# A decoder of seven stages: the next stage's first norm, the last weights and the memsets are placed elsewhere

### What is the reference?

```python
def _layernorm(x, axis=-1, eps=1e-05):
    m = jnp.mean(x, axis=axis, keepdims=True)
    v = jnp.var(x, axis=axis, keepdims=True)
    return (x - m) / jnp.sqrt(v + eps)
...
# a0, a2: causal attention of the normed rows (a2 with a linear position bias), added to x
# x0:     cross attention of the normed rows with the context, added to x
# a1:     x = norm(x), norm again with ln1_g and ln1_b, full attention, added to x
# mlp, experts: a dense MLP, a router over 8 experts and the experts' MLP, added to x
# x1:     gated cross attention, heads of 64, added to x
# swiglu: x + (silu(n @ w_gate) * (n @ w_up)) @ w_down, n = norm(x), integer weights / 127
```

### What does the change do?

Image 0's norm for x0, a1 (both of its norms), x1 and swiglu is computed on VectorE and GpSimd in the stage ahead (steps next_stats and next_apply): in a0 and a2 during the last quarter of image 6, in x0 and x1 among the units of the last image. The blocks that only cleared semaphores are gone; SyncE clears them inside the next stage, in a1 ahead of its weight loads, in x0 and mlp behind them. The integer weights of swiglu are loaded in x1, through one tile, and scaled there by GpSimd. The memsets of the attentions are on VectorE: Mx and V ahead of all steps, max_rows and all_max behind image 1's second apply. Image 1's norm in the attentions is spread among image 0's four projections. In x0 and x1 some steps have other places: rows ahead of context, statistics one unit earlier, apply behind mix (x0), out ahead of the folds and context one unit ahead of keys (x1).

```diff
 # attention
+                        if norm_twice:
+                            clear(sp, C)
...
+                    later = norms(1)
+                    share = -(-len(later) // (3 if norm_twice else 2))
+                    for k, i in enumerate(HALVES):
                         side(6 + i // 2, "qk", 0, i)
                         step("stack", 0, i)
-                    for one in norms(1):
-                        step(*one)
+                        for one in later[share * k:share * (k + 1)]:
+                            step(*one)
...
+                        if ahead and b + 2 == B:
+                            extra = [("next_stats",), ("next_rstd",), ("next_apply",)]
...
-                                if n == 1:
-                                    for i in range(4):
-                                        nc.gpsimd.memset(Mx[i][:], 0.0)
-                                    for i in range(2):
-                                        last = nc.gpsimd.memset(V[i][:, :, :, HD:32], 1.0)
...
-                                if paired and n == 4:
-                                    nc.gpsimd.memset(all_max[:], MAXS)
-                                    for i in range(2):
-                                        last = nc.gpsimd.memset(max_rows[i][:], 0.0)
...
+                                if paired and arg == (1, 1, QT - 1):
+                                    nc.vector.memset(all_max[:], MAXS)
+                                    for i in range(2):
+                                        last = nc.vector.memset(max_rows[i][:], 0.0)
...
-            if not add_experts:
-                with nc.Block() as block:
-                    @block.sync
-                    def _(sp):
-                        for name in ATTENTION_SEMS:
-                            sp.sem_clear(A[name])
 # cross_attention (x0)
+                    side("rows", 0)
                     side("context", 0)
-                    side("rows", 0)
...
-                        if b < B and t == 1 and b + 2 < B:
+                        if t == 0 and b + 2 < B:
                             step("stats", b + 2)
+                        if b == B - 1:
+                            step(("next_stats", "next_apply")[t % 2], t // 2)
...
-                                    step("apply", b + 2)
                         if t == 2 and 0 <= b - 1 < B:
                             side("mix", b - 1)
+                        if t == 2 and b + 2 < B:
+                            step("apply", b + 2)
...
+                            elif kind == "next_stats":      # GpSimd
+                                pool.wait_ge(C["ahead_stats"], n)
+                                pool.wait_ge(C["xn_ready"], B * QT)
+                                link(nc.gpsimd.tensor_scalar_add(var_eps[:], mv[:, :, 1], EPS))
+                                nc.gpsimd.tensor_tensor(out=rstd[:], in0=var_eps[:], in1=half_neg[:], op=ALU.pow)\
+                                    .then_inc(C["ahead_rstd"], 1)
...
+                            elif kind == "next_apply":      # VectorE
+                                dve.wait_ge(C["ahead_rstd"], n)
+                                dve.wait_ge(C["rows_ready"], B)
+                                for t in range(QT):
+                                    nc.vector.tensor_scalar((xn if arg[0] else first_kept)[:, t, :],
+                                                            first_kept[:, t, :] if arg[0] else x_tile(0, t),
+                                                            mv[:, t, 0:1], rstd[:, t:t + 1], ALU.subtract, ALU.mult)\
+                                        .then_inc(C["ahead_kept"], 1)
 # gated_cross_attention (x1)
+                        if b in (2, 3, 4) and t == 3:
+                            step("quant", b - 2)
+                        if b == B - 1 and t < 2:
+                            step(("next_stats", "next_apply")[t])
...
+                            elif kind == "quant":           # GpSimd
+                                pool.wait_ge(C["wi_in"], n * 16)
+                                nc.gpsimd.tensor_scalar(ff[arg[0]][:].rearrange("p k n -> p (k n)"), wi[:], 1.0 / 127.0, 1.0,
+                                                        ALU.mult, ALU.mult).then_inc(C["wi_free"], 1)
 # swiglu
-                        n = load(sp, wi[:, 0, :].rearrange("p (k n) -> p k n", k=DC), a["w_gate"].rearrange("(k p) n -> p k n", p=P))
...
-                        for i, w in enumerate((wg, wu, wd)):
-                            last = nc.vector.tensor_scalar(w[:].rearrange("p k n -> p (k n)"), wi[:, i, :], 1.0 / 127.0, None, ALU.mult)
```

More of the change, by code:

```diff
@@ L244, in load, with clear @@
             return 16
+        def clear(sp, sems):
+            for sem in sems.values():
+                sp.sem_clear(sem)
         def load_x(sp, b, sem):
@@ L325, in attention @@
                 OT = sb(st, tag + "OT", [P, 2, S])
-                kept = [sb(st, f"{tag}kept{i}", [P, QT, D]) for i in range(4)] if norm_twice else None
+                kept = [first_kept] + [sb(st, f"{tag}kept{i}", [P, QT, D]) for i in range(1, 4)] if norm_twice else None
                 Y = [sb(st, f"{tag}Y{i}", [P, QT, D]) for i in range(2)] if add_experts else None
@@ L468, in plan @@
                                     step("stack", b + 1, HALVES[kt])
-                                for one in extra[each * s_:each * (s_ + 1)]:
+                                for one in extra[each * s_:each * (s_ + 1)] if b + 2 < B else extra[s_ - 12:s_ - 11] if s_ >= 12 else ():
                                     step(*one)
@@ L604, in _ @@
                                         .then_inc(A[f"y_in{b % 2}"], 16)
+                            elif kind == "next_rstd":
+                                pool.wait_ge(A["ahead_stats"], 1)
+                                link(nc.gpsimd.tensor_scalar_add(var_eps[:], mv[:, :, 1], EPS))
+                                nc.gpsimd.tensor_tensor(out=rstd[:], in0=var_eps[:], in1=half_neg[:], op=ALU.pow)\
+                                    .then_inc(A["ahead_rstd"], 1)
+                            elif kind == "rstd" and norm_twice and arg[0] == 0:
+                                pool.sem_inc(A["rstd_ready"], 1)
                             elif kind == "rstd":
@@ L869, in link @@
                             dve.wait_ge(A["dve_link"], at["link"])
+                        for i in range(4):
+                            nc.vector.memset(Mx[i][:], 0.0)
+                        for i in range(2):
+                            last = nc.vector.memset(V[i][:, :, :, HD:32], 1.0)
+                        last.then_inc(A["ones_ready"], 1)
                         for kind, arg, n, bank in steps:
                             if kind == "max" and n == 1:
-                                dve.wait_ge(A["ones_ready"], 1)
-                            if kind == "add":
+                                dve.wait_ge(A["ones_ready"], 1 + paired)
+                            if kind == "next_stats":
+                                dve.wait_ge(A["apply_done"], B * QT)
+                                dve.wait_ge(A["x_done"], 2)
+                                for t in range(QT):
+                                    last = nc.vector.bn_stats(stats[:, t, :], x_tile(0, t))
+                                link(last)
+                                for t in range(QT):
+                                    last = nc.vector.bn_aggr(mv[:, t, :], stats[:, t, :])
+                                last.then_inc(A["ahead_stats"], 1)
+                            elif kind == "next_apply":
+                                dve.wait_ge(A["ahead_rstd"], 1)
+                                dve.wait_ge(A["rows_ready"], 2 * B)
+                                for t in range(QT):
+                                    nc.vector.tensor_scalar(xn[:, t, :], x_tile(0, t), mv[:, t, 0:1], rstd[:, t:t + 1],
+                                                            ALU.subtract, ALU.mult)
+                            elif kind in ("stats", "apply") and norm_twice and arg[0] == 0:
+                                if arg[-1] == QT - 1:
+                                    if kind == "stats":
+                                        dve.sem_inc(A["stats_ready"], 1)
+                                    else:
+                                        dve.sem_inc(A["apply_done"], QT)
+                            elif kind == "add":
                                 b, t = arg
@@ L1244, in _ @@
                                 act.wait_ge(C["rstd_ready"], n)
-                                if b:
+                                if b == 0:
+                                    act.sem_inc(C["xn_ready"], QT)
+                                else:
                                     act.wait_ge(C["rows_ready"], b)
-                                for t in range(QT):
+                                for t in range(QT if b else 0):
```

(61 more changed lines are left out.)

91 lines of the change are left out of this document (45 added, 46 removed).

### What does the profiler show before the change?

One profiled execution on the slowest core, in us unless ns is written; L12 is line 12 of the kernel. 1 busy time (PEld: TensorE's weight loads), 2 busy tenths in 40 slices (PEclk: granted clock), 3 DMA queues, 4 the chain that ended last, 5 costly groups with the idle time before them and its releaser, 6 DMA issues. The chain is left out here.

```text
span 3096.0 us, 39081 instructions
## 1 busy us (share of the span) xinstructions
PE 2753.5 (89%) x15196; PEld 1625.5 (53%) x15196; DVE 1572.3 (51%) x2571; ACT 1102.4 (36%) x1456; POOL 629.5 (20%) x809
## 2 busy tenths in 40 slices
PE   7999997885899998699989999599999799997999
PEld 3445444553233222366668888355555567675555
DVE  4667765665888888333101111277777344442322
ACT  2444443442455655312112222144444333331110
POOL 2334333333123221100400000212110122220000
PEclk8899998997999999799999999799999899998999
DMA  6325222101011111210145555443342100000000
GB/s 92 43 35 70 30 28 70 46 1 44 29 45 53 42 36 35 85 54 16 53 131 186 183 188 161 73 55 50 42 56 29 60 2 1 1 1 31 20 14 20
DMA packets 152811, 171.00 MB, mean 55 GB/s; under 512 B 25916, under 2 KB 139324, under 8 KB 152636
## 3 DMA queue, kind: packets, MB, share of 16 engines
q1 hardware_dynamic: 147672, 154.28, 21.8%
q0 software_dynamic: 4992, 14.69, 1.5%
HBM read 88.42 MB, written 25.17 MB: 37 GB/s over the span
## 5 line engine op out<-in xcount | busy, mean ns | idle before, releaser
L917 DVE TENSOR_REDUCE a1Mx<-ps 128x2 f32<-128x1024 f32 x256 | 306.4, 1211 | 45.2 <-PE ps L743 40.9
L828 ACT ACTIVATE a1Pt<-ps 128x1024 f32<-128x1024 f32 x256 | 256.6, 1022 | 161.9 <-PE ps L721 161.7
L917 DVE TENSOR_REDUCE a0Mx<-ps 128x4 f32<-128x512 f32 (+2 forms) x192 | 197.4, 1039 | 80.4 <-PE ps L703 79.0
L917 DVE TENSOR_REDUCE a2Mx<-ps 128x4 f32<-128x512 f32 (+2 forms) x192 | 197.4, 1040 | 70.3 <-PE ps L703 70.2
L828 ACT ACTIVATE a2Pt<-ps 128x1024 f32<-128x1024 f32 (+1 forms) x192 | 164.1, 880 | 104.5 <-PE ps L703 104.5
L828 ACT ACTIVATE a0Pt<-ps 128x1024 f32<-128x1024 f32 (+1 forms) x192 | 163.9, 879 | 102.6 <-PE ps L726 101.1
L2236 ACT ACTIVATE e_hT<-ps,e_b 128x256 f32<-128x256 f32 x192 | 80.5, 470 | 301.1 <-PE ps L2200 301.1
L2209 PE MATMUL ps<-e_w,e_hT 128*128 128x256 f32 x768 | 172.2, 383 | 12.2 <-ACT e_hT L2236 12.2
L703 PE MATMUL ps<-mask_q,identb 128*128 128x128 bf16 (+2 forms) x704 | 176.1, 250 | 0.0
L2200 PE MATMUL ps<-e_xsT,e_w 128*128 128x256 f32 x768 | 171.3, 382 | 3.5 <-DMA e_w<-L_ffn_W 3.5
L2209 PEld LDWEIGHTS ps<-e_w,e_hT 128*128 128x128 f32 x768 | 144.2, 190 | 36.5 <-ACT e_hT L2236 18.1
(11 more groups left out here) (300 smaller groups left out, 5095.9 us busy)
## 6 DMA issues: line engine op xcount, KB each, us to landing
e_w<-L_ffn_W SPq DMA_DIRECT2D x48, 1024.0 KB, 7.5
a0Q<-a0parts SPq DMA_DIRECT2D x64, 128.0 KB, 4.2
a0K<-a0parts SPq DMA_DIRECT2D x64, 128.0 KB, 5.8
a1Q<-a1parts SPq DMA_DIRECT2D x128, 64.0 KB, 2.6
a1K<-a1parts SPq DMA_DIRECT2D x128, 64.0 KB, 2.6
a2Q<-a2parts SPq DMA_DIRECT2D x64, 128.0 KB, 4.0
a2K<-a2parts SPq DMA_DIRECT2D x64, 128.0 KB, 5.7
sorted_rows<-x0zeros SPq DMA_DIRECT2D x8, 768.0 KB, 4.0
```

The costliest lines, as they stand in the source:

```text
L828: nc.scalar.activation(to[:, hs[0]:hs[-1] + 1, 0:w], unit_view(bank, len(hs), w), ACT.Exp, scale=1.0 / math.sqrt(HD)).then_inc(A["exp_done ...
L917: nc.vector.reduce_max(cols, unit_view(bank, len(hs), w), AX.X).then_inc(A["max_done"], 1)
```

### What were the times without the change?

| | us |
|---|---|
| median of 3 runs (3082.84 to 3088.19) | 3087.87 |
| the profiled execution's own time | 3097.77 |
| its span | 3096.0 |
| busy: PE / DVE / ACT / POOL | 2753.5 / 1572.3 / 1102.4 / 629.5 |

### What did the forecast say?

TensorE was busy 89% of the span, its idle time at stage borders lying on the path that sets the end; terms 17 + 5.5 + 9 - 6 + 7.6 + 5 + 5 + 4 - 5 gave 42 us off, so 3046 us, range 3026 to 3066.

### What happened to the run time?

The kernel now needs 1.5% less time.

The changed kernel takes 3040.5 us, median of 4 runs (3038.25 to 3049.9), against 3088.03 us for the kernel before on the same chip: a ratio of 0.985, 95% interval 0.9832 to 0.9867, so 47.5 us less. The forecast was 3046 us, 3026 to 3066.

A forecast was written before the change was run, and what follows sets the result against it.

The forecast's parts named there:

- last border, clock included: From x1 to swiglu: rows normed and weights scaled beforehand let the transpose start at once, 16 us off; clock 1 to 2.
- a1's first projection: Start of a1: the weights, in at 730.22, stay the limit; projections start near 731 instead of 736.82, 5.5 us less.
- image 1's rows in a1: In a1: image 1's norm, spread among the projections with the memset behind it, comes some 9 us nearer.
- a1's norms in x0's last image: Two statistics and an apply ahead of x0's last scores, VectorE waiting there for GpSimd in order: 6 us more.
- borders a0-x0, a1-mlp, a2-x1: Smaller gains where these stages meet: a0 to x0 2.6 us, a1 to mlp 2.6, a2 to x1 2.4.
- x0's loop: In x0: the mix copy no longer stands behind the apply; 5 us off, from 20.9 us of L1166's waits.
- x1's order: In x1: the changed order of steps was listed as a smaller term, 4 us off.
- image 1's norm spread (-5): Image 1's norm in a0 and a2 together was to save 5 us.
- norms ahead and memsets (+5): Given back: norms taken ahead in a0, a2 and x1, and the VectorE memsets, 5 us more.
- The border of a2 and x1: Where a2 meets x1: a smaller term, 2.4 us off.
- The strongest way to be slower: VectorE waits in order for GpSimd's rstd; at 15 us in each of four hosting stages, 3100 us; slower had chance 0.04.

### Why the prediction held, and which of its terms did not

The main cause of the measured 47.5 us is idle time of TensorE in three places, by the profiled executions. The loop of x0 lost 33.0 us, since the statistics of the image after next are taken a unit (a quarter image) earlier, GpSimd makes rstd, one over the standard deviation, from them earlier, and ScalarE no longer stands idle for it with the copy behind it that TensorE needs. With the statistics at their old unit and the norm ahead of that copy again, x0 took 264.4 us against 225.8; with the statistics alone put back it took 240.1. x1 lost 19.1 us by its order, and took 374.3 us with the order put back alone, against 374.3 before the change and 355.1 after. The last border, x1 to swiglu, lost 17.7 us, 13.3 of them by the weights, as swiglu took 284.3 us with the weights loaded and scaled there again, against 271.1. Taken back are 12.7 us in a0 and 11.4 us in x0's last image; of a0's, an unknown part is chance, as six executions with the same a0 code took 466.0 to 484.1 us.

The total, 47.5 us off against 42 forecast, came out within the range because errors of both signs met, not because each term was right. Luck is in it too: the two profiled executions lie 55.6 us apart.

| term of the sum | forecast | measured by the traces | how |
|---|---|---|---|
| last border, clock included | -17 | -17.7 | swiglu 288.81 to 271.08 |
| a1's first projection | -5.5 | -5.3 | after x0's end: 17.67 to 12.39 |
| image 1's rows in a1 | -9 | -2.1 | projection to rows: 26.57 to 24.48 |
| a1's norms in x0's last image | +6 | +11.4 | its transposed rows to x0's end: 56.67 to 68.06 |
| borders a0-x0, a1-mlp, a2-x1 | -7.6 | -5.4 | first keys 11.47 to 8.99, transposes 13.86 to 10.97, keys 13.20 to 13.16 |
| x0's loop | -5 | -33.0 | keys of image 0 to rows of image 7: 181.67 to 148.71 |
| x1's order | -4 | -19.1 | x1 374.27 to 355.13 |
| a0 and a2: image 1's norm spread (-5), norms ahead and memsets (+5) | 0 | +13.5 | a0 +12.7, a2 +0.8 |

The measured terms sum to 57.7 us off, 2.1 more than the spans differ by; most of that lies in mlp and the experts, whose border gained 2.9 us while the whole of them gained 1.2.

- The last border was read rightly from the chain of waits: load, conversion, norm and transpose stood one behind the other with nothing else on TensorE, so what is taken out of it is taken out of the time.
- The first projection of a1 was sized rightly by its weights: with the norm gone, they are the next wait.
- x0's loop is the term that was mis-sized most. The forecast took the gain to be that the copy of mix (the attention's result, which must be copied out before TensorE computes the next image's values) no longer stands behind the four activations of the norm, and charged 5 of 20.9 us of waits. What ended last was one step further up: the norm itself waited 4.33 us for rstd, and rstd for GpSimd, which takes its steps in order and stood at another one. With the norm put back ahead of the copy alone the kernel took 3036.7 us and x0 225.9 us, so with early statistics that order did not matter; with late ones it was worth 24.3 us (x0 264.4 against 240.1), five times the forecast. The price was also more than the idle time. In the kernel before, an image took 30.47 us with a granted clock of 0.93 to 0.94 in most windows of the loop; with the change 24.32 us at 1.00.
- x1's order (4 us forecast) was priced by its rows in the list of waits, loosely, and gave near five times that. In the old order the 45 us windows of the middle of its loop have TensorE busy for 39.95 and 43.60 us in turn; in the new one for 44.1 us or more in all of them.
- Spreading image 1's norm among image 0's projections paid in a1 only 2.1 us of the 9 forecast. By the trace the two memsets of 1.76 us, with 0.38 us ahead of each, stood on VectorE ahead of the last step that empties a bank of the projections, and TensorE waited 6.57 us for that step. No run moved the memsets.
- In x0's last image, where a1's norms are now taken (6 us more forecast, 11.4 measured), VectorE does wait for GpSimd in order, as forecast, 3.45 us and then 1.96 us; TensorE then waits 5.31 us for a multiply of GpSimd, and its next eight transposes take 1.97 us in place of 1.04. The forecast of 6 us named no term for work at half clock; no run took these norms out of x0 to price the parts. The timeline of the changed kernel there:

```profile
677.87 1.38 DVE L1369 TENSOR_SCALAR kept<-X,mv,rstd 128x256 f32<-128x256 f32 x4 [3.45 <-POOL rstd L1148]
...
685.09 1.97 PE L1244 MATMUL ps<-ident,x0Pq 128*128 128x128 f32 x8 [5.31 <-POOL x0Pq L1169]
```

- a0 is the step that failed in kind. The norms ahead in a0, a2 and x1 and the memsets were given 5 us together, as work that all but fits in. A wait of VectorE of 1.33 us for GpSimd, and an apply of 2.00 us beside GpSimd's masks instead of 1.38, made TensorE idle for 2.76 us, and from 428 to 451 us the granted clock was 0.50. With the apply one unit later the idle stretch was gone and the clock stayed 1.00: the last part of a0, from image 5's projection out, took 73.3 us, against 78.2 to 86.9 in six executions with the apply right behind rstd and 71.5 before, and the whole kernel took 3023.1 us. The half clock lasted 7 to 27 us behind the same idle stretch, and what sets its length stays open.
- The border of a2 and x1 gained nothing (2.4 us forecast), for a reason that can be read in the code but that no run tested: ScalarE waits for the stage's weights ahead of the step that releases image 0's rows, so the rows were still transposed 9.8 us after a2's end.

The strongest way to be slower was named rightly as in-order waiting of VectorE for GpSimd; it stands behind the 5 to 14 us at a0's end and, by the trace, behind x0's 11.4 us, against the 15 us each that it was priced at, but only 0.8 us in a2, where GpSimd has no masks to apply and VectorE's apply had no wait.

### What carries over to other kernels?

When an engine's wait ends on a step of another in-order engine, follow it to the first input that was late, and ask what that engine was doing when its own input lay ready: the statistics here were done at 553.0 us and used at 560.8. A step taken ahead in a full loop stands safer one unit behind the step that feeds it than right behind: right behind it cost a0 5 to 14 us, though a2, where GpSimd was free, only 0.8. Two moves can stand in for each other: put back alone, one of x0's moves cost nothing and the other 14.3 us, together 38.7. And a wait that leaves TensorE idle is priced with the matmuls behind it at the clock that follows, not by its length alone.

### What did the runs show of the hardware?

- One idle stretch of 2.76 us in a0's loop, which had kept TensorE 3.2 to 3.9 us busy in each 4 us, was followed by 23 us at a granted clock of 0.50 (1.2 GHz), through which TensorE is shown busy for 23.00 of 23.00 us; then it was 1.00 (2.4 GHz) again. Five other executions of the same code had the same idle stretch, and 7, 10 and three times 27 us at 0.50 behind it. The end of a0 took 5 to 14 us more than with the idle stretch removed, up to five times its length. The Trainium skill, in "TensorE: Matmul & The Clock Gate", Part 1, says that the array is held at 1.2 GHz unless recent activity releases it, and that there are two levels only; the trace agrees on the two levels, and in the changed kernel shows TensorE busy all through the 23 us at the lower one.
- GpSimd's work slows VectorE's apply: four tiles took 1.38 us alone, 2.00 us beside masks in a0, 2.96 us beside a multiply of 1.90 us in x0, and 8.13 us beside memsets of 6.95 us in the kernel before. By single instructions, a tile takes 0.40 us alone, and one that meets GpSimd's work 0.72 us (two tiles, masks of 0.63 to 0.68 us), 1.99 us (the multiply) and 7.17 us (both memsets). "SBUF — State Buffer" of the Trainium skill, in the section "SBUF: two separate sides", calls the port pair of the two engines an exclusive lock, held for a whole instruction; the times agree with a lock, and in the last case one tile was held through two instructions.
- VectorE's memset of 128 x 4096 f16 is shown as 128 x 2048 uint32 and takes 1.76 us; GpSimd took 6.95 us for two of them.
